# Low halves of squared activations moved from VectorE to GpSimd, between its indirect sends

## The diff under test

The low halves of the first three batches (24 blocks) are made by GpSimd with the same subtraction, and VectorE's calls of them inside `wkv` go away. VectorE keeps the 8 of the fourth batch, and waits once for the 24 before it begins on them. GpSimd's queue is one list over the 24 blocks: after block J it issues the sends that SEND_AT names (batch, first send, count), and by SUM_AT the additions of a batch's shared result. The wait for slot numbers (`rows_ready`) stands ahead of a batch's first send. The fourth batch's 16 sends follow in one row, as before.

```diff
@@ wkv(n) on VectorE
-                low_at(n - 1, 2)
...
-                low_at(n, 0)
                 if n >= 2 and n % NC != 1:
                     flat_low(n - 2)
                 if n >= 1:
                     divide(o, num_sum)
-                low_at(n, 1)
-
-            def low_at(n, part):
-
-                if n >= 0 and block_at(n, part) is not None:
-                    h_low(block_at(n, part))
...
             wkv(NT)
             flat_low(NT - 1)
+            dve.wait_ge(s_hl, NJ * (B - 1))
             choose(B - 1)
             h_low(NJ * (B - 1) + 2)
             slots(B - 1)
@@ GpSimd
-            def send(b):
+            def h_low(J):
+
+                pl.wait_ge(s_hh, J + 1)
+                pl.tensor_tensor(hl[:, J % 3, :], hq[:, J % 2, :], hh[:, J % 3, :].bitcast(FP), ALU.subtract).then_inc(s_hl, 1)
+
+            def rows_ready(b):
 
                 x = b % 2
                 if b == 0:
...
                 pl.wait_ge(s_w, b + 1)
                 pl.wait_ge(s_place, b + 1)
                 pl.sem_inc(s_go, 1)
-                for i in range(NI):
-                    for k in range(K):
-                        pl.indirect_dma_start(rows[:, :], bass.IndirectOffsetOnAxis(ap=place_of[:, b, i * K + k:i * K + k + 1], axis=0),
-                                              rowt[:, x, i, :], None,
-                                              bounds_check=E * CAP - 1, oob_is_err=False).then_inc(s_sent[x], 16)
-
-            for b in range(B):
-                if b == 1:
-                    pl.wait_ge(s_base, 16 * B)
-                if b >= 1:
-                    add_shared(b - 1)
-                send(b)
+
+            def send(b, first, count):
+
+                for m in range(first, first + count):
+                    pl.indirect_dma_start(rows[:, :], bass.IndirectOffsetOnAxis(ap=place_of[:, b, m:m + 1], axis=0),
+                                          rowt[:, b % 2, m // K, :], None,
+                                          bounds_check=E * CAP - 1, oob_is_err=False).then_inc(s_sent[b % 2], 16)
+
+
+            SEND_AT = {7: (0, 0, 6), 8: (0, 6, 2), 9: (0, 8, 2), 10: (0, 10, 3), 11: (0, 13, 3),
+                       13: (1, 0, 4), 14: (1, 4, 2), 15: (1, 6, 4), 16: (1, 10, 2), 17: (1, 12, 2), 18: (1, 14, 2),
+                       21: (2, 0, 6), 22: (2, 6, 6), 23: (2, 12, 4)}
+            SUM_AT = {9: 0, 17: 1, 23: 2}
+            for J in range(NJ * (B - 1)):
+                h_low(J)
+                if J in SEND_AT:
+                    b, first, count = SEND_AT[J]
+                    if first == 0:
+                        rows_ready(b)
+                    send(b, first, count)
+                if J in SUM_AT:
+                    if SUM_AT[J] == 0:
+                        pl.wait_ge(s_base, 16 * B)
+                    add_shared(SUM_AT[J])
+            rows_ready(B - 1)
+            send(B - 1, 0, NI * K)
             add_shared(B - 1)
```

## The computation

```python
# forward and reverse scans over the tokens (k = v = fside)
a = a * decay + ek_t * v_t
b = b * decay + ek_t
num, den = nf + nb - ekv + euk * vf, df + db - ek + euk
flat = sigmoid(r) * num / max(den, 1e-8) * (0.8 + 0.2 * tf)
# routing: 4 of 8 groups, then 4 of 32 experts, 256 slots in each expert
xe = zeros(E, CAP, D).at[e_flat, pos].set(flat[tok], mode='drop')
h = relu2(einsum('ecd,ehd->ech', xe, up_w)); ye = einsum('ech,edh->ecd', h, down_w)
# shared path: 1024 hidden columns; relu2(x) = max(x, 0) ** 2
shared = relu2(flat @ shared_up_w.T) @ shared_down_w.T
out = x + routed + shared
```

## Baseline

| | |
|---|---|
| median of 3 runs | 562.75 us |
| profiled execution | 561.77 us, span 560.0 us |
| busy, whole span | PE 422.5, VectorE (DVE) 394.2, ScalarE (ACT) 347.7, GpSimd (POOL) 218.0 us |
| 80 to 120 us | PE 26.9, DVE 38.9, ACT 23.8, POOL 0.4 of 40 us; granted clock 0.87 |
| 120 to 160 us | PE 28.7, DVE 36.7, ACT 23.0, POOL 24.5; 0.91 |
| 160 to 200 us | PE 34.1, DVE 38.5, ACT 24.4, POOL 16.9; 0.96 |
| 200 to 240 us | PE 35.6, DVE 34.1, ACT 24.4, POOL 8.8; 0.96 |
| 240 to 280 us | PE 38.0, DVE 25.7, ACT 21.4, POOL 23.4; 1.00 |
| 280 to 300 us | PE 20.0, DVE 3.9, ACT 6.6, POOL 14.0 of 20 us; 1.00 |

### One profiled run, no edit

How to read it: one execution, slowest core, us unless ns; L and a number is a source line. 1 busy time by engine, 2 the same in 40 slices (tenths; PEclk the granted TensorE clock), 3 DMA queues, 4 the chain that set the end, 5 groups by cost and what they waited for, 6 DMA issues and landing times. The chain is left out here.

```text
span 560.0 us, 7879 instructions
## 1 busy us (share of the span) xinstructions
PE 422.5 (75%) x2365; PEld 352.6 (63%) x2365; DVE 394.2 (70%) x738; ACT 347.7 (62%) x528; POOL 218.0 (39%) x164
## 2 busy tenths in 40 slices
PE   0043792877789797989998999999999999995000
PEld 0022572655566565767887989999999999994000
DVE  5999689999899969994513677777777677771000
ACT  5655483765567484553544688888888888883000
POOL 1000000038501852057474175566655666553330
PEclk9997796997999898999999899999999999999555
DMA  7899864567911215008505987788997778819596
GB/s 245 330 338 415 301 256 163 211 251 240 260 47 38 83 62 75 2 13 321 77 15 202 335 264 264 258 282 262 302 276 263 263 273 255 220 23 322 81 173 126
DMA packets 46971, 114.63 MB, mean 205 GB/s; under 512 B 13701, under 2 KB 13829, under 8 KB 46880
## 3 DMA queue, kind: packets, MB, share of 16 engines
q1 hardware_dynamic: 22256, 73.15, 37.5%
q0 software_dynamic: 18752, 18.53, 18.4%
q10 hardware_dynamic: 5936, 22.63, 10.2%
HBM read 73.22 MB, written 70.25 MB: 256 GB/s over the span
## 5 line engine op out<-in xcount | busy, mean ns | idle before, releaser
L1131 POOL DMA_INDIRECT slot_rows<-token_rows,slot_of_choice x64 | 76.2, 1191 | 88.1 <-issue 58.7
L1160 POOL DMA_INDIRECT out_rows<-y,slot_token x34 | 62.2, 1829 | 52.1 <-ACT y L711 40.4
L1160 POOL DMA_INDIRECT half_sum<-y,slot_token x30 | 56.2, 1875 | 50.4 <-ACT y L711 45.7
L354 PE MATMUL bank<-shared_down,h_hi 128*128 128x512 f32 x128 | 54.0, 422 | 22.1 <-DVE h_lo L885 20.3
L1040 DVE TENSOR_TENSOR parts<-work,parts 128x1024 fp32r<-128x1024 f32 x32 | 39.2, 1225 | 41.8 <-ACT parts L672 41.7
L711 ACT ACTIVATE y<-bank,slot_weight 128x512 f32<-128x512 f32 x64 | 43.8, 689 | 30.4 <-PE bank L356 20.8
L354 PE MATMUL bank<-parts,shared_up 128*128 128x512 f32 x128 | 53.0, 414 | 3.8 <-ACT token_rows L653 2.2
L355 PE MATMUL bank<-shared_down,h_hi 128*128 128x512 f32 x128 | 51.8, 405 | 0.0
L356 PE MATMUL bank<-shared_down,h_lo 128*128 128x512 f32 x128 | 51.7, 404 | 0.0
L355 PE MATMUL bank<-parts,shared_up 128*128 128x512 f32 x128 | 51.6, 403 | 0.0
L356 PE MATMUL bank<-parts,shared_up 128*128 128x512 f32 x128 | 51.4, 401 | 0.0
(11 more groups left out here) (157 smaller groups left out, 1231.1 us busy)
## 6 DMA issues: line engine op xcount, KB each, us to landing
slot_rows<-zeros ACTq DMA_DIRECT2D x7, 2560.0 KB, 13.1
slot_rows_in<-slot_rows SPq DMA_DIRECT2D x32, 560.0 KB, 6.2
work<-upT SPq DMA_DIRECT2D x32, 512.0 KB
work<-downT SPq DMA_DIRECT2D x32, 512.0 KB
work<-kT SPq DMA_DIRECT2D x16, 256.0 KB, 4.6
work<-xT SPq DMA_DIRECT2D x16, 256.0 KB, 3.7
half_sum<-zeros ACTq DMA_DIRECT2D x2, 2048.0 KB, 8.4
out_rows<-y POOLq DMA_DIRECT2D x16, 256.0 KB, 6.6
```

The costliest lines, as they stand in the source:

```text
L354: pe.matmul(dst, lhs[0], rhs[0], start=first, stop=False)
L1131: pl.indirect_dma_start(rows[:, :], bass.IndirectOffsetOnAxis(ap=place_of[:, b, i * K + k:i * K + k + 1], axis=0), rowt[:, x, i, :], None, ...
L1160: pl.indirect_dma_start(dst[:, :], bass.IndirectOffsetOnAxis(ap=token[:, e % RAW, h:h + 1], axis=0), yb[:, 2 * x + h, :], None, compute_op ...
```

## On the chip

New time over old: 1.032, so slower.

The changed kernel takes 581.63 us, the median of 4 runs (580.75 to 582.07), against 563.07 us for the kernel before. The ratio is 1.032, with a 95% interval of 1.0296 to 1.0343: 18.6 us slower. The profiled execution has a span of 580.4 us against 560.0.

A forecast was written before the change was run, and what follows sets the result against it. VectorE was taken to bound the kernel where the change acts, TensorE from about 255 us. VectorE's gain of 3 us, 10 us of tail and 2 us saved by TensorE summed to +5: 567.5 us, range 554 to 576.

The forecast's parts named there:

- VectorE's balance: VectorE, up to batch 2's slot numbers: 17 us gained from splits and waits, less 14 of hindrance, leaving a gain of 3.
- VectorE is freed of 12.6 us of splits: VectorE before batch 2's slot numbers at 242.17 us: 21 splits of some 0.6 us each removed, 12.6 us.
- GpSimd and VectorE hinder each other for 0.7 us a split, 14 us in all: GpSimd's splits reading SBUF beside a saturated VectorE: some 0.7 us of hindrance a split, 14 us over 21.
- Half of the 8.5 us that VectorE waited for high halves comes back elsewhere: VectorE's queue: up to 8.5 us of waits on ScalarE removed, half returning elsewhere, so 17 us remain of 21.
- The tail of sends and splits takes 19 us from the slot numbers instead of 9.3, so about 10 land on the path: GpSimd after batch 2's slot numbers: twelve sends and two splits, 19 us to the last split against 9.3, +10 on the path.
- TensorE saves some 2 us on earlier splits: TensorE before the tail: it no longer waits for earlier splits, some 2 us off the sum.
- The other side: GpSimd reads without hindering VectorE, which gains 17 us; the tail takes 10 back: 556 us. Chance of any faster result 0.36.

## Review

### Why the prediction missed

The forecast was 567.5 us (554 to 576), about 5 us slower than the kernel before, with a chance of 0.54 for slower. Measured were 581.6 us against 563.1, slower by 18.6. The direction was right; the size was not, and the time lies outside the range.

**Main cause of the slowdown.** A split is the subtraction on a 128x512 block that makes its low half, for which TensorE waits. The last two splits of the third batch stand in GpSimd's in-order queue behind six and twelve indirect sends. In the changed kernel the high half of block 23, the batch's last, is ready at 253.9 us and its low half at 267.6, and TensorE does not begin the fourth batch before it. With all 16 sends of that batch moved behind the splits, the kernel took 567.7 us, 6.0 above the kernel before instead of 18.6: the sends between the splits cost 12.6 us. With only the last three splits on GpSimd and the sends between them, and the other 21 on VectorE as before, it took 579.4 us, 17.7 us more than before. In both comparisons the last block's first matmul moves by 12.2 us.

**Second cause.** GpSimd's splits, which read two operands, hold up VectorE's two-input operations. With the sends behind the splits and memsets in place of the splits, which occupy GpSimd about as long but read nothing, the kernel took 553.1 us instead of 567.7. With the sends behind the splits and without those reads, the move would have gained 8.6 us over the kernel before.

**The step that failed.** The main cause was foreseen, at 10 us. What failed most is VectorE's balance: it was to gain 3 us and lost 3.9. That is 7 of the 14 us missed, about half from the hindrance by GpSimd (17.3 us, not 14) and half from waits (0.8 us saved, not half of 8.5). The other misses are 2 us of the tail, 2 us that TensorE was to save, 1.5 us of clock, which the sum left out, and 1 us in the experts' stage and behind it.

Point by point:

- *VectorE is freed of 12.6 us of splits.* Right, and the memset kernel bears it out: its slot numbers for batch 2 come 9.8 us earlier, with 3.7 us of waits for ScalarE's exponential grown to 12.0.
- *GpSimd and VectorE hinder each other for 0.7 us a split, 14 us in all.* The mechanism was right, the size too low: VectorE's operations grew by 17.3 us up to the slot numbers of batch 2, 0.8 us a split.
- *Half of the 8.5 us that VectorE waited for high halves comes back elsewhere.* This term was mis-sized. Nearly all of it came back: VectorE's waits in 60 to 250 us went from 13.9 to 13.1 us, with 8.3 on ScalarE's exponential and 2.6 on TensorE's turned logits. The slot numbers came 3.9 us late: -12.6 of splits, -0.8 of waits, +17.3 of hindrance.
- *The tail of sends and splits takes 19 us from the slot numbers instead of 9.3, so about 10 land on the path.* Right in kind, 2 us short: it took 21.5 us (246.07 to 267.55). Split 21 started 0.5 us after the slot numbers and took 1.85, since its high half was late; the sum had it done before them.
- *TensorE saves some 2 us on earlier splits.* None of it reached the path. Its waits for splits went down from 20.3 to 18.4 us, 10.7 of which are in the tail; ahead of the tail they fell to 7.7, but its waits for ScalarE's relu, which frees the buffer of the `up` product, went from 1.7 to 10.0 us.
- *Left out: the clock.* TensorE stood idle for 7.2 and 3.5 us in the tail, and the granted clock there was 0.68 and 0.67. From the last block's first matmul to the fourth batch's routing passed 9.4 us instead of 8.0. With the sends behind the splits the clock stayed at 1.00 and the same way took 8.0 us.
- *The other side: 556 us if the reads were harmless.* They were not. The memset kernel, with the tail removed too, took 553.1 us.

These steps give -12.6 - 0.8 + 17.3 + 12.1 + 1.5 = 17.5 us, the delay of the fourth batch's routing in the trace. What remains, 1 us to the difference of the medians and 3 to that of the profiled spans, appears in the trace after the experts' first matmul. From there to their last one pass 209.5 us instead of 207.3, and 208.8 to 209.0 in the three other kernels, the memset one too. So it hangs neither on the sends between the splits nor on GpSimd's reads; its cause stays open.

### What to carry to other kernels

Before work is moved to GpSimd, look at what stands ahead of it in that in-order queue: an indirect send of 128 rows holds it for 1.28 us, so a short operation for which TensorE waits belongs ahead of six of them, not behind. A two-operand operation on GpSimd also takes time from a saturated VectorE: here 0.8 us for each split (the 128x512 subtraction that makes a low half), which would have cost VectorE 0.6 us itself. A wait that disappears with the moved operation is no gain yet: here the next waits in the same queue took nearly all of it back.

### What the runs showed of the hardware

- A 128x512 float32 subtraction on GpSimd took 1.28 us when undisturbed and up to 2.72 us beside VectorE, against 0.69 on VectorE. The Trainium skill, "GPSIMD Engine Reference", section 3.1, gives 4497 ns for a float32 addition of two operands of 2,048 columns; a quarter of that is 1.12 us, an estimate from that page, and the trace's 1.28 decides.
- VectorE and GpSimd took turns: a 0.67 us two-input operation of VectorE took 1.72 us, and a 1.22 us one 2.69 us, beside one of these subtractions (a split) on GpSimd; with memsets on GpSimd instead both kept their 0.67 and 1.22 us. The Trainium skill, "SBUF — State Buffer", section "Who interferes with whom", says that a VectorE instruction with two SBUF inputs contends with a GpSimd instruction that reads SBUF, not with one that only writes it. The traces agree. The same page, section "Summary: rules for kernel authors", says that the second one to issue is blocked until the first has finished. By the recorded starts that is so where the split at 180.02 us met a scan (2.18 us instead of 1.28), and not in three other places of the changed kernel: there VectorE's operation started 0.3 to 0.6 us before the split, and it was the one that was stretched, while the split took its 1.28 to 1.30 us.

```profile
173.94 2.69 DVE L865 SCALAR_TENSOR_TENSOR work<-work 128x1024 f32<-128x1024 f32 x1
174.25 1.30 POOL L1109 TENSOR_TENSOR h_lo<-h_square,h_hi 128x512 fp32r<-128x512 f32 x1
```

- The scans mostly made GpSimd wait rather than the other way round: their mean stayed at 1219 ns in the changed kernel. In the kernel with the sends behind the splits one scan took 2.30 us, at 247.42 us, where two splits followed each other on GpSimd, and another took 3.02.
- After waits of 8.3 and 4.2 us on TensorE (the kernel with the last three splits alone on GpSimd) the granted clock over 250 to 270 us was 0.66 instead of 1.00, and the next step took 2.3 us longer.
